# The work between two attentions and their feed-forwards pulled into the attention loops, and half of a mask written by ScalarE

**Profiler page.** How to read it: one execution, slowest core, us unless ns; L and a number is a source line. 1 busy time by engine, 2 the same in 40 slices (tenths; PEclk the granted TensorE clock), 3 DMA queues, 4 the chain that set the end, 5 groups by cost and what they waited for, 6 DMA issues and landing times.

```text
span 559.2 us, 10233 instructions
## 1 busy us (share of the span) xinstructions
PE 472.5 (84%) x3829; PEld 362.1 (65%) x3829; DVE 282.4 (50%) x822; ACT 191.5 (34%) x376; POOL 181.0 (32%) x303
## 2 busy tenths in 40 slices
PE   1577899998826999989999999999289868897887
PEld 1343556555526888979999999998146545655466
DVE  3626666666453766162333323336856748563441
ACT  1343444444422544321122111222034545636621
POOL 8712202022004001064143133774510245645420
PEclk9989999999955899999999999999768979667789
DMA  8668753411000001010110103000341605100001
GB/s 246 155 221 268 160 154 91 127 42 28 2 1 1 0 2 39 1 38 2 39 39 0 38 0 77 1 1 18 96 128 36 147 19 145 30 14 2 1 21 56
DMA packets 37294, 34.70 MB, mean 62 GB/s; under 512 B 18177, under 2 KB 29057, under 8 KB 37249
## 3 DMA queue, kind: packets, MB, share of 16 engines
q1 hardware_dynamic: 35136, 33.05, 22.2%
q10 hardware_dynamic: 2112, 1.05, 0.7%
HBM read 20.85 MB, written 13.24 MB: 61 GB/s over the span
## 4 chain that ended last, share of the span: by engine, by line
PE 71%; DVE 13%; ACT 5%; issue 4%; DMA 3%; POOL 3%; SPq 1%; DVEq 0%; ACTq 0%; POOLq 0%
PE bank L1387 20%; PE bank L1274 7%; PE bank L1226 6%; PE bank L1381 5%; PE bank L1383 5%; PE bank L1382 5%; PE bank L1244 3%; ACT pT L648 3%; PE bank L1250 3%; DVE negmax L892 3%; PE bank L1257 3%; PE bank L1225 3%; PE bank L1301 2%; PE bank L1491 2%; DMA ctxT<-in_ctxT 1%
## 5 line engine op out<-in xcount | busy, mean ns | idle before, releaser
L1387 PEld LDWEIGHTS bank<-w2b,hid 128*128 128x128 f32 x1024 | 119.8, 192 | 2.7 <-issue 0.5
L1387 PE MATMUL bank<-w2b,hid 128*128 128x128 f32 x1024 | 121.0, 276 | 0.0
L892 DVE TENSOR_REDUCE negmax<-bank 128x4 fp32r<-128x480 f32 x128 | 83.6, 657 | 63.8 <-PE bank L1226 62.8
L1226 PE MATMUL bank<-kd,qs 128*128 128x480 f32 x128 | 71.3, 561 | 6.0 <-DVE negmax L892 3.6
L648 ACT ACTIVATE pT<-bank 120x512 f32<-120x512 f32 x128 | 67.0, 600 | 26.7 <-PE bank L1250 17.8
L730 ACT ACTIVATE hid<-bank 128x512 f32<-128x512 f32 x48 | 28.7, 598 | 112.7 <-PE bank L1383 110.9
L1381 PE MATMUL bank<-xh,w1h 128*128 128x512 f32 x128 | 54.4, 425 | 1.5 <-DVE hid L1058 1.5
L1274 PE MATMUL bank<-pT,vb 120*18 120x128 f32 x1024 | 46.6, 306 | 9.5 <-ACT pT L648 9.1
L551 POOL TENSOR_TENSOR x_all<-x_all,ytmp 128x512 f32<-128x512 f32 x24 | 30.9, 1289 | 73.3 <-DVE ytmp L1064 67.4
L468 POOL COPY vb<-vals 120x128 f32<-120x128 f32 x32 | 9.4, 297 | 139.1 <-PE bank L1274 130.4
L1383 PE MATMUL bank<-xh,w1l 128*128 128x512 f32 x128 | 51.3, 400 | 0.0
(11 more groups left out here) (201 smaller groups left out, 700.9 us busy)
## 6 DMA issues: line engine op xcount, KB each, us to landing
qs<-qx SPq DMA_DIRECT2D x32, 192.0 KB
kd<-kx SPq DMA_DIRECT2D x128, 45.0 KB
qx<-qh SPq DMA_DIRECT2D x16, 256.0 KB, 3.0
kx<-hid SPq DMA_DIRECT2D x3, 720.0 KB, 6.6
qx<-ql SPq DMA_DIRECT2D x8, 256.0 KB, 3.7
w1b<-in_w SPq DMA_DIRECT2D x8, 256.0 KB, 2.6
w2b<-in_w SPq DMA_DIRECT2D x8, 256.0 KB, 3.1
kx<-yo_all SPq DMA_DIRECT2D x2, 960.0 KB, 8.9
```

The source lines that it names most:

```text
L892: V.tensor_reduce(negmax[:, g, :, MAXROW], SQ[(5 * b + g) % 2][:, 0:J * S2].rearrange("p (j k) -> p j k", j=J), X, ALU.max, negate=True).t ...
L1226: T.matmul(dst, qs[b // TT % 2][:, g, b % TT, :], kd[b % 3][:, g, :, :].rearrange("p j k -> p (j k)"), start=(l == 1), stop=True).then_inc ...
L1387: last = T.matmul(bank[s % 2][:, b * D:(b + 1) * D], hid[s % 2][:, k, b * P:(b + 1) * P], w2b[s // TG][:, k, :], start=(k == 0), stop=(k = ...
```

**Timings so far.**

| | before |
|---|---|
| median of 3 runs, us | 561.75 |
| lowest and highest, us | 555.39 and 563.0 |
| profiled execution: its own time and its span, us | 560.94 and 559.2 |
| mean granted TensorE clock, share of full | 0.904 |
| TensorE (PE) busy | 472.5 us, 84% |
| VectorE (DVE) busy | 282.4 us, 50% |
| ScalarE (ACT) busy | 191.5 us, 34% |
| GpSimd (POOL) busy | 181.0 us, 32% |
| PE on the chain that ended last | 71% |

**Task.**

```python
def _L0_xattn_ref(query_tokens, key_or_value_tokens, mask, Wq, bq, Wk, bk, Wv, bv, Wo, bo):
    ...
    scores = jnp.einsum('bhqd,bhkd->bhqk', q, k) / jnp.sqrt(jnp.float32(dh))
    scores = jnp.where(mask[:, None, :, :] == 0, jnp.float32(-1000000000.0), scores)
    attn = jax.nn.softmax(scores, axis=-1)
    out = jnp.einsum('bhqk,bhkd->bhqd', attn, v)
...
def _L0_ffn_ref(x, Wr, W1, W2):
    ...
    probs = jax.nn.softmax(xf.astype(jnp.float32) @ Wr, axis=-1)
    topk_probs, topk_experts = jax.lax.top_k(probs, TOP_K)
    cap = max(math.ceil(t * TOP_K * CAP_FACTOR / N_EXPERTS), 1)
    for e in range(N_EXPERTS):
        ...
        vals, idx = jax.lax.top_k(g_masked, cap)
        ...
        h = jax.nn.relu(xe @ W1[e]) @ W2[e]
        y = y.at[idx].add(g[:, None] * h)
...
x = x + _L0_xattn_ref(_layernorm(x, axis=-1), ctx_1024, mask_BxSxS2_if1, L0_xattn_Wq, L0_xattn_bq, L0_xattn_Wk, L0_xattn_bk, L0_xattn_Wv, L0_xattn_bv, L0_xattn_Wo, L0_xattn_bo)
x = x + _L0_ffn_ref(_layernorm(x, axis=-1), L0_ffn_Wr, L0_ffn_W1, L0_ffn_W2)
x = x + _L1_xattn_ref(_layernorm(x, axis=-1), ctx_1024, L1_xattn_Wq, L1_xattn_Wk, L1_xattn_Wv, L1_xattn_g_v, L1_xattn_b_v, L1_xattn_Wout, L1_xattn_g_out, L1_xattn_b_out)
x = x + _L1_ffn_ref(_layernorm(x, axis=-1), L1_ffn_w1, L1_ffn_b1, L1_ffn_w2, L1_ffn_b2)
```

**Patch.** The norms, transposes and logits of the groups 0 and 1 move into the loop of attention 0 (the split of groups 0 and 1 on GpSimd too), and the first experts' up matmuls stand between the last steps of that loop; logits and transposes of groups 2 and 3 stand among the first experts' matmuls. The router's count waits for its data and uses the slots of the groups 2 to 7. The end of attention 1 and the last feed-forward are interleaved in the same way. The second group of scores changes places with the output projection (scores 1 before project_out), and three of the four max_rows matmuls run at the end of the step before. In attention 0 a transposed mask is loaded, GpSimd makes it a bf16 bias, and ScalarE copies it to the banks 0 and 1 of the transposed scores (from tile 1 on), so that two mask matmuls are left, now ahead of the scores. The store of the keys of attention 1 is issued two steps later.

```diff
                 if l == 0:
-                    sp.wait_ge(k_low[1], TG)
-                    store_keys(1, 0, KEYS)
+                    sp.wait_ge(m_bias, TG)
+                    sp.dma_start(maskT_i[0:S2, :, :], t["maskT"]).then_inc(ld_maskT, 16)
                     sp.wait_ge(k_stored[0], 96)
                 for i in range(-1, B - 3):
                     if i >= 0:
                         spread_keys(i + 3)
                     if l == 0 and i == 1:
+                        sp.wait_ge(k_low[1], TG)
+                        store_keys(1, 0, KEYS)
+                    if l == 0 and i == 2:
                         late_loads()
                     if l == 0 and i in (3, 5):
                         load_expert((i - 3) // 2, (i - 3) // 2)
...
+                mask_turned(0)
                 bias(1)
                 for i in range(B - 2):
-                    if group_turned_at(i + 1) is not None:
-                        queries(l, group_turned_at(i + 1))
-                        bias(group_turned_at(i + 1))
+                    if group_turned_at(i + 2) is not None:
+                        queries(l, group_turned_at(i + 2))
                     values(i + 2)
+                    if i + 1 in (1, 2, 3):
+                        mask_turned(i + 1)
+                    if i in (1, 5):
+                        bias(2 + i // 5)
...
-                    if l == 1 and group_after(i + 2, 9) is not None:
-                        tiles_rstd(group_after(i + 2, 9))
-                    if l == 1 and group_after(i + 2, 11) is not None:
-                        last_bias(group_after(i + 2, 11))
-
-            attention(0)
-
-            for tg in range(TG):
+                    if l == 1 and group_after(i + 2, 13) is not None:
+                        last_bias(group_after(i + 2, 13))
+                    if l == 0 and group_after(i + 2, 6) is not None:
+                        n = group_after(i + 2, 6)
+                        pool.wait_ge(a["out_stat"], TT * n + TT)
+                        pooled_rstd(2, st_all, slice(TT * n, TT * n + TT), ln[0]["rstd"])
+                    if l == 0 and group_after(i + 2, 10) is not None:
+                        split_tiles(group_after(i + 2, 10))
+
...
+            attention(0)
+            power(0, slice(B - TT, B))
+            split_tiles(2)
+            split_tiles(3)
+            pool.wait_ge(v_stat, B)
+            pooled_rstd(1, st_v, slice(0, B), v_rstd)
...
                         nc.scalar.activation(pT[0:S2, j, :, :], ST[j][0:S2, :].rearrange("k (g q) -> k g q", g=G),
                                              ACT.Exp, scale=SCALE).then_inc(a["probs"], 1)
 
+                def mask(b):
+                    act.wait_ge(mT_ready, b // TT + 1)
+                    act.wait_ge(a["probs"], 4 * (b - 1) + 2)
+                    for j in range(2):
+                        nc.scalar.copy(ST[j][0:S2, :].rearrange("k (g q) -> k g q", g=G), wide(mbT[0:S2, b, :], [S2, G, P], 1)).then_inc(st_masked, 1)
+
...
                         exps(i - 1, (2, 3))
                     if there(i - 2):
                         oT_copy(i - 2)
+                    if l == 0 and i > 0 and there(i):
+                        mask(i)
...
                         o_copy(i - 1)
                     if l == 1 and group_after(i, 7) is not None:
                         n = group_after(i, 7)
                         act.wait_ge(y_rstd, n + 1)
                         normalised_group(yo_all[:, TT * n:TT * n + TT, :], yo_all, 4, n).then_inc(y_norm, 1)
-                    if l == 1 and i < B + 1 and group_after(i, 10) is not None:
-                        normalised_tiles(1, group_after(i, 10))
...
+                        oT_copies[0](B - 1)
+                    if s == 2 and k == 1:
+                        act.wait_ge(r_logit, 1)
+                        nc.scalar.activation(pr[:, :, :], ra[:, :, :], ACT.Exp).then_inc(r_exp, 1)
+                if s < 2:
+                    turned_tiles(0, 2 + s, bank[2])
                 if s:
                     keep(s - 1)
...
                         norm_o(i - 2)
                     if there(i - 3):
                         tile_stat(i - 3)
...
                         for b in range(TT * n, TT * n + TT):
                             V.bn_stats(st_all[:, b, :], x_all[:, b, :]).then_inc(x_stat, 1)
+                    if l == 0 and i < B and group_after(i, 10) is not None:
+                        kept_logits(group_after(i, 10), bank[0])
                     if l == 0 and there(i):
                         V.bn_stats(st_v[0:S2, i, :], vals[0:S2, i, 1, :]).then_inc(v_stat, 1)
...
+            dve.wait_ge(ln[0]["turned"], 2)
+            for b in range(TT):
+                last = normalised(xs[1][:, b, :], x_all, 2, B - TT + b)
+            last.then_inc(ln[0]["last_tile"], 1)
+            kept_logits(2, bank[3])
+            kept_logits(TG - 1, bank[3])
 
 
             dve.wait_ge(ln[0]["logits_sb"], TG)
...
-            group = slice(B - TT, B)
-            aggregate(4, part=group)
-            rstd_by_power(4, group)
+            group, two = slice(B - TT, B), slice(B - 2 * TT, B)
+            dve.wait_ge(x_stat, 3 * TT)
+            aggregate(4, part=two)
+            rstd_by_power(4, two)
+            dve.wait_ge(at[1]["q_turned"], TG)
+            dve.wait_ge(ln[1]["turned"], 1)
+            for b in range(TT):
+                last = normalised(xs[0][:, b, :], x_all, 4, B - 2 * TT + b)
+            last.then_inc(ln[1]["last_tile"], 1)
             for b in range(B - TT, B):
                 last = normalised(yo_all[:, b, :], yo_all, 4, b)
             link(last)
...
                             pe.wait_ge(m_relu[k], 4 * E)
+                    if l == 0:
+                        for j in range(0 if b == 0 else 2, J):
+                            T.matmul(ST[j][0:S2, :], mb_all[:, b, :], wide(identb[:, :], [P, G, P], 1), start=True, stop=False,
+                                     skip_group_check=True)
+                        if b:
+                            pe.wait_ge(st_masked, 2 * b)
                     for g in range(G):
                         for j in range(J):
                             r = slice(32 * j, 32 * j + 32)
                             last = T.matmul(ST[j][0:S2, g * P:(g + 1) * P], kd[b % 3][r, g, j, :], qm[r, g, :],
-                                            start=(l == 1 or g == 0), stop=(l == 1), skip_group_check=True)
-                            if l == 1 and g == G - 1:
+                                            start=(l == 1), stop=(l == 1 or g == G - 1), skip_group_check=True)
+                            if g == G - 1:
                                 last.then_inc(a["scoresT"], 1)
-                    if l == 0:
-                        for j in range(J):
-                            T.matmul(ST[j][0:S2, :], mb_all[:, b, :], wide(identb[:, :], [P, G, P], 1), start=False, stop=True,
-                                     skip_group_check=True).then_inc(a["scoresT"], 1)
...
-                def max_rows(b):
-
-                    pe.wait_ge(a["max_ready"], 4 * b + 4)
-                    for g in range(G):
+
+                def max_rows(b, gs):
+
+                    pe.wait_ge(a["max_ready"], 4 * b + gs[-1] + 1)
+                    for g in gs:
                         last = T.matmul(SQ[(5 * b + 4) % 2][:, g * P:(g + 1) * P], negmax[:, g, :, :].rearrange("p j r -> p (j r)"), identr[:, :],
                                         start=True, stop=True)
-                    last.then_inc(a["max_rows"], 1)
+                    if gs[-1] == G - 1:
+                        last.then_inc(a["max_rows"], 1)
 
                 def pv(b, n):
...
-                for i in range(-1, B + 2):
+                for i in range(-1, B):
                     late = group_projected_at(i - 1) is not None
                     if there(i):
-                        max_rows(i)
+                        max_rows(i, (3,))
                     if there(i + 1):
                         scores(i + 1, 0)
                     if there(i - 2) and not late:
                         turn_o(i - 2)
                     if there(i - 1):
                         pv(i - 1, 0)
...
+                    if there(i + 1):
+                        scores(i + 1, 1)
                     if there(i - 2) and not late:
                         project_out(i - 2)
-                    if there(i + 1):
...
+                        max_rows(i + 1, (0, 1, 2))
                     if there(i - 1):
                         turn_back(i - 1)
                     if group_turned_at(i) is not None:
...
-            attention(0)
-            turned_all(0)
+                turn_o(B - 2)
+                pv(B - 1, 0)
+                project_out(B - 2)
+                pv(B - 1, 1)
+                first_up(0)
+                turn_back(B - 1)
+                first_up(1)
+                turn_o(B - 1)
+                first_up(2)
+                project_out(B - 1)
```

(132 more changed lines are left out.)

108 lines of the change are left out of this document (55 added, 53 removed).

**Predicted.** TensorE was taken to bound the kernel nearly everywhere, except in the stage between attention 0 and the experts. The sum was 561.75 - 17 - 4 - 3 - 6, about 531 us, with a range of 518 to 545 us.

**Effect.** Change in run time: -5.2%.

| | before | after |
|---|---|---|
| median, us | 559.53 (4 runs) | 529.89 (4 runs) |
| lowest and highest, us | 555.39 and 563.0 | 528.54 and 533.6 |
| ratio after to before, 95% interval | | 0.9484 [0.9394, 0.9574] |
| span of the profiled execution, us | 559.2 | 531.9 |
| mean granted TensorE clock | 0.904 | 0.920 |

The change made the kernel about 30 us faster. The two profiled spans, 559.2 and 531.9 us, differ by 27.3 us. Four marks cut them into stretches: the first and the last block of transposed scores of attention 0, the first pair of experts that runs in the steady loop, and the end of the experts.

The account below looks back on a forecast made before the run.

Parts of the forecast that it names:

- the stage: Between attention 0 and the experts: 24.5 us removed, 5 and 3 us given back, net minus 17 us.
- the mask: In attention 0, two of four mask matmuls go in 15 tiles: at most minus 7 us, taken as minus 4.
- the turned maxima: Three of four max_rows matmuls no longer follow the last maximum, for which TensorE idled 10.4 us: minus 3 us.
- the end with attention 1: At the end, 15.8 us of matmuls from the last norm shrink; with attention 1's shorter tail, minus 6 us.
- The rival that the prediction named: In attention 0 ScalarE's late mask writes cost TensorE its clock, a late router count stalls first experts: 563 us.

**Why the time came out as predicted, and which step of the prediction missed.**

The forecast was 531 us with a range of 518 to 545 us; the kernel took 529.89 us. The main cause is that the stage between attention 0 and the experts is gone: with it alone put back the kernel took 548.69 us, 20.4 us more than the 528.25 us of the changed kernel, and 17.0 to 17.4 us of these stand in the stretches that the stage touches. Of the four terms of the sum the stage and the mask held, the turned maxima were of a wait that was not worth what it showed, and the last, the end with attention 1, agrees in size, but no run shows its cause. That the whole came within 2 us is partly luck: 3 us were booked for turned maxima that bring almost nothing and a loss at the start was left out, while the stage brought about 1 us more than booked and 1.3 us of the loop, which had the maxima and an exchanged order of scores and projection behind them, were not told apart.

1. The stage, forecast minus 17 us (24.5 us removed, 5 us for transposes and logits and 3 us for the router's count given back; the sum of these is 16.5). This held, though what was given back lay elsewhere. Removed were 24.46 us at a granted clock of 0.50, which is the lower of the two levels, 1.2 GHz, in a stretch where TensorE had been waiting for norms. From the last block of transposed scores to the steady experts the kernel gained 20.9 us, so 3.5 us came back in that stretch, and 2.7 to 3.1 us more were paid in attention 0's loop, for the norms and transposes that moved there. So 6.2 to 6.6 us were given back, where the forecast had 8, and the net is about 18 us, of which 0.9 us go with taking the norms' roots on GpSimd (with the stage put back but the roots left there it took 23.56 us). The router's count, though it starts later, did not become a limit: VectorE begins to add the gated outputs at 215.49 us instead of 237.53 us, 22.0 us earlier, as the matmuls around it. But its slack is nearly used up: VectorE had been done 11.10 us ahead of that addition before, and is done 1.19 us ahead of it after.

2. The mask, forecast minus 4 us. This held in size and in mechanism. The undisturbed step is 6.20 us with the whole mask on TensorE and 5.76 us with half of it on ScalarE; the loop is shorter by 4.8 to 5.0 us. ScalarE's writes took 608 ns each, as the 600 ns of an exponential had let estimate, and leaving them out altogether shortens the loop by only 1.05 us. What the forecast left out is the price at the start: the load of the transposed mask and the work on it put the first block of transposed scores 1.6 to 1.8 us later in two pairs of profiles, each pair on one chip. That is no more than the 1.9 us by which the start of the changed kernel itself differs between two profiles, so the size of this price is uncertain. Net 3.0 to 3.4 us.

3. The turned maxima, forecast minus 3 us because three of four of these matmuls no longer follow the last maximum, "for which TensorE idled 10.4 us". This is the step that failed. The idle time did fall, to 3.2 us, but with the four turns together again the kernel took 527.44 us against 528.25 us, and the loop of attention 0 only 0.3 us more, which is within what it repeats to. With the turns together TensorE waited 8.6 us for maxima and 12.1 us for exponentials, with them apart 3.4 and 17.0 us: the sum stays, 20.7 and 20.4 us. TensorE takes its matmuls in the order of the program and so arrived earlier at the next one whose input wasn't ready. A wait can be booked as a gain only as far as the waits behind it don't take it up, and here the next one was for ScalarE's exponentials.

4. The end with attention 1, forecast minus 6 us. In the profiled pair it was 5.3 us; no run puts this part of the change back, so its cause is argued from stretches. From the last product with the values to the end the kernel took 41.4 us before (517.80 to 559.2), 38.35 and 39.13 us in two profiles of the changed kernel, so 2.3 to 3.1 us less. The matmuls behind the last norm did shrink as forecast, from 15.81 us (539.95 to 555.76) to 11.56 us (510.23 to 521.79, in the second of these profiles), but the stretch ahead of them, from the last product to their start, grew from 22.15 to 24.06 us (486.17 to 510.23); there VectorE now also norms the third group, which took 1.11 us on the chain of waits. From the end of the experts to attention 1's first block of transposed scores the changed kernel took 1.2 to 1.4 us more (18.07 us before, 19.50 and 19.26 us after). The rest is attention 1 itself, and its length is not a property of the kernel alone: in two profiles of the very same changed kernel it took 103.87 and 94.50 us from the first block of transposed scores to the last product. Here are those windows, of the kernel after, of its repetition, and of the kernel before (busy us of each engine, then the granted clock):

```profile
core 0: us, PE busy (x) PEld busy (x) DVE busy (x) ACT busy (x) POOL busy (x), PEclk, DMA share, GB/s
389.68:493.55 103.87, 90.95 (x978) 60.40 (x977) 62.40 (x142) 50.16 (x115) 32.21 (x84) 0.76 0.30 70
```

```profile
391.67:486.17 94.50, 79.00 (x978) 52.45 (x977) 62.12 (x143) 50.09 (x115) 32.37 (x84) 0.91 0.32 77
```

```profile
410.28:517.80 107.52, 90.73 (x981) 58.85 (x980) 62.80 (x143) 52.30 (x120) 43.35 (x127) 0.77 0.28 68
```

In the first two the instructions are the same 978 matmuls; VectorE and ScalarE are busy for the same time; the granted clock differs, 0.76 and 0.91, and TensorE's busy time with it. The kernel with the stage and the whole mask put back has the same attention 1 too and took 101.68 us for it at a clock of 0.78 (410.09 to 511.77 us). Before, the stretch took 107.52 us at 0.77, so at nearly that clock the changed attention 1 is 3.7 to 5.8 us shorter, an estimate from one profile of the kernel before. Its undisturbed step at full clock did not change (5.13 us before, 5.11 to 5.12 us after), so the gain lies in steps with more work or a lower clock. With the end and the start of the attention this makes 4.5 to 7.7 us, around the forecast 6; which of the moved instructions earns it stays open.

The rival that the prediction named, ScalarE's writes coming late in every step and TensorE losing its clock in attention 0, did not happen: the writes end over 1.6 us early in an undisturbed step, TensorE waited 1.0 us in all for them between 60 and 150 us, and the granted clock over the loop stayed at 1.00.

On the experts' first matmuls after the old stage the trace shows what half a clock costs: before, three 512-column matmuls in a row start 0.42 to 0.43 us apart (180.84, 181.27, 181.69 us), in the changed kernel at full clock 0.22 to 0.23 us apart (159.25, 159.48, 159.70 us). The Trainium skill, "TensorE: Matmul & The Clock Gate", section "Wait — 56ns, not 53.3ns?", gives 426.7 and 215.7 ns for the two levels. The trace agrees at the lower level and shows about 10 ns more at the upper one.

**What to carry to other kernels.**

Look first for stretches in which the bounding engine is mostly idle between two dense stages: moving their work into the loops on either side gained about 18 us here, while the two refinements inside the dense loop that were put back alone, the turned maxima and the mask, were worth 0.3 us, no more than the loop repeats to, and 4.8 us there. Idle time of an engine is a gain only if the waits behind it don't grow by as much; add up all its waits of a step before and after, not the one that the edit takes away. An engine with idle time in each step can take over work from the bounding one nearly for nothing (16.9 us of writes cost 1.05 us), but its inputs must be loaded and laid out at the start, which cost some 1.6 to 1.8 us here.

**What the runs showed of the hardware that was not expected.**

The granted clock of attention 1 differs from one execution of the same program to the next: 0.76 and 0.91 on the same stretch, 9.4 us apart. The stage begins behind 12 us with little for TensorE to do (2.22 of 12.04 us busy before, 2.23 of 12.43 us after), and between 400 and 415 us the granted clock was 0.58 and 0.85 in two profiles of the changed kernel. Why it differs, no run here shows. An undisturbed step at full clock is the same before and after, 5.11 to 5.13 us. On one chip four executions of one kernel spread from 526.98 to 539.2 us, with a mean granted clock of 0.947 and 0.908 at these ends. That spread is larger than most of the effects measured, so a stretch that does not depend on it is the better ruler.

The first tile keeps all four mask matmuls on TensorE ahead of the scores. The Trainium skill, "PSUM — Partial Sum Buffer", section "The four PSUM rules", says that writes of ScalarE do not change the bits by which a later matmul adds or overwrites, and that the bits are set where an earlier matmul wrote; by that, it takes earlier matmuls into these banks, such as the first tile's, for later ones to add to ScalarE's bias. No run here shows it, as the mask of these inputs hides nothing and the bias is zero.
